# Position bias built as a block diagonal ahead of the query input, query projection in one piece, five fillers directly behind the first logits

**Trace summary.** The page is one execution under the profiler, slowest core; times in us unless marked ns, Lnnn a source line. Parts: engine busy times, 40 slices in busy tenths (PEclk is TensorE's granted clock), DMA queues, the critical chain, the costliest instruction groups (busy, mean ns, idle before and its releaser), DMA issues.

```text
span 62.2 us, 1640 instructions; the slowest of 8 cores (60.0 to 62.2 us)
## 1 busy us (share of the span) xinstructions
PE 56.2 (90%) x624; PEld 44.5 (72%) x624; DVE 37.8 (61%) x123; ACT 34.5 (55%) x94; POOL 22.3 (36%) x53
## 2 busy tenths in 40 slices
PE   4999999979999898949979989999997999999940
PEld 1373998946648687749727678888995987899930
DVE  0108407435974914895995937999930579998220
ACT  4304162053669558499787965779533388783200
POOL 5721402825848329960499228400000320000000
PEclk9999999999999999999999999999999999999999
DMA  0599999999999920000000000000000000000001
GB/s 0 123 142 298 254 287 334 338 275 319 302 342 311 374 100 0 0 11 11 0 0 0 0 0 11 5 0 0 0 0 0 0 0 0 0 11 0 0 0 42
DMA packets 2172, 6.05 MB, mean 97 GB/s; under 512 B 370, under 2 KB 1140, under 8 KB 1780
## 3 DMA queue, kind: packets, MB, share of 16 engines
q1 hardware_dynamic: 2164, 5.94, 31.7%
HBM read 5.88 MB, written 0.07 MB: 96 GB/s over the span
## 4 chain that ended last, share of the span: by engine, by line
PE 87%; ACT 6%; issue 2%; DVE 1%
PE ps L558 12%; PE ps L295 11%; PE ps L523 7%; PE ps L526 6%; PE ps L529 6%; PE ps L542 4%; PE ps L478 4%; PE ps L375 3%; PE ps L320 3%; PE ps L344 2%; PE ps L459 2%; PE ps L434 2%; PE ps L469 2%; PE ps L449 1%; PE ps L301 1%
## 5 line engine op out<-in xcount | busy, mean ns | idle before, releaser
L295 PE MATMUL ps<-const-bfloat16-1.0 128*128 128x512 bf16 x20 | 7.6, 504 | 0.8 <-PEq L1207 0.8
L758 ACT ACTIVATE tanh_f<-ps,st_half_t 128x256 f32<-128x256 f32 x16 | 7.1, 470 | 1.6 <-PE ps L529 1.0
L814 POOL TENSOR_TENSOR w_lo<-w_sb,w_hi 128x512 fp32r<-128x512 f32 x6 | 7.4, 1268 | 0.0
L523 PE MATMUL ps<-w_hi,nT_hi 128*128 128x512 f32 x16 | 6.7, 418 | 0.7 <-ACT nT_hi L625 0.7
L1129 DVE SCALAR_TENSOR_TENSOR h_f<-ps,rt_w,a_f 128x256 f32<-128x256 f32 x16 | 7.0, 476 | 0.0
L526 PE MATMUL ps<-w_lo,nT_hi 128*128 128x512 f32 x16 | 6.4, 402 | 0.0
L529 PE MATMUL ps<-w_hi,nT_lo 128*128 128x512 f32 x16 | 6.0, 392 | 0.0
L1124 DVE SCALAR_TENSOR_TENSOR a_f<-tanh_f,ps 128x256 f32<-128x256 f32 x16 | 5.9, 413 | 0.0
L625 ACT ACTIVATE hT_f<-ps 128x512 f32<-128x512 f32 (+1 forms) x8 | 4.4, 545 | 2.6 <-PE ps L542 1.6
L880 POOL TENSOR_TENSOR st_half_t<-st_ms,power 128x1 f32<-128x1 f32 x2 | 1.1, 550 | 11.9 <-DVE st_ms L1112 9.5
L295 PEld LDWEIGHTS ps<-const-bfloat16-1.0 128*128 128x128 bf16 x20 | 2.0, 114 | 3.6 <-issue 2.9
(11 more groups left out here) (220 smaller groups left out, 123.6 us busy)
## 6 DMA issues: line engine op xcount, KB each, us to landing
w_sb<-in_w SPq DMA_DIRECT2D x3, 1024.0 KB, 13.0
woutT_sb<-in_w_outT SPq DMA_DIRECT2D x1, 512.0 KB, 7.2
wq_sb<-in_w_q SPq DMA_DIRECT2D x1, 512.0 KB, 8.4
gates_sb<-in_gates SPq DMA_DIRECT2D x1, 320.0 KB, 4.4
ups_sb<-in_ups SPq DMA_DIRECT2D x1, 320.0 KB, 5.6
downs_sb<-in_downs SPq DMA_DIRECT2D x1, 320.0 KB, 6.4
wqkv_sb<-in_w_qkv SPq DMA_DIRECT2D x1, 192.0 KB, 6.4
att_sb<-in_att SPq DMA_DIRECT2D x1, 192.0 KB, 6.6
```

The source lines that it names most:

```text
L295: pe.matmul(ps[:, bank, :], ones[:, 0:P], ones, start=True, stop=True)
L523: pe.matmul(ps[:, GU_BANKS[e], :], nT_hi[:], w13_hi[:, e, :], start=True, stop=False)
L758: act.activation(tanh_f[:, e, :], ps[:, GU_BANKS[e], 0:F], ACT.Tanh, scale=st[l]["half_t"][:]).then_inc(s["tanh_f"], 1)
L814: pool.tensor_tensor(w13_lo[:, e, :], w13_sb[:, e, :], w13_hi[:, e, :].bitcast(F32), ALU.subtract).then_inc(s["w13_lo"], 1)
```

**Timings so far.**

| what | value |
|---|---|
| median of 3 runs (lowest, highest) | 64.14 us (63.4, 64.55) |
| the profiled execution: its own time | 63.92 us |
| its span on the slowest core, core 0 | 62.2 us |
| spans of the other cores | 60.0 to 62.0 us (core 2: 60.0) |
| PE busy on core 0 | 56.2 us (90%) |
| DVE, ACT, POOL busy | 37.8, 34.5, 22.3 us |
| chain that ended last, by engine | PE 87%, ACT 6%, issue 2%, DVE 1% |

**Computes.**

```python
# 1 mixture of experts on the input; its router also sees a condition for each sequence
logits = (x @ wt.T + repeat(cond @ wg.T)) / 2
y = sum_top2(softmax(logits), (leaky(x @ w_gate[e]) * (x @ w_up[e])) @ w_down[e]) + shared_expert(x)
# 2 attention of 16 heads of width 8; the softmax is over the heads; then the residual
x = x + softmax(q @ k.T * 8**-0.5, axis=heads) @ v @ w_proj + b_proj
# 3 attention of 16 heads of width 64, with one null key, a mask, and a position bias
xn = ln(x) * g_norm
q, (k, v) = xn @ Wq, xn @ Wkv
h = silu(ln(pos @ w0 + b0) * g0)
h = silu(ln(h @ w1 + b1) * g1) @ w2 + b2          # 16 values for each distance
bias = h[i - j + n - 1]                           # [heads, queries, keys]
sim = l2norm(q) * q_scale @ (l2norm(k) * k_scale).T * 8 + bias
out = ln(softmax(masked(sim)) @ v @ Wout) * g_out
# 4 a feed-forward mixture of 8 experts (router, top 2, SwiGLU), run twice; then the residual
x = x + ffn_twice(out)
```

**Change tried.**

- PE: five fillers instead of three behind the first logits, and ahead of the first `rel_center`. `rel_turn(1)` moves ahead of the output projection's centring. The second layer of the small network is added up from `rel_b` and `rel_u` in PSUM, straight into a block diagonal in bank 5, whose constant `b2` comes from a matmul with `block` and `b2_block`; one filler instead of three stands there. `bias_mm` is spread out: one group ahead of the softmax transposes, one between them, two behind them, three behind the value matmuls, one behind the projection that ends in `xgT`. `queries` are issued in one go, and the key transpose stands ahead of the first `query_squares`. `wout_center` uses banks 6 and 0.
- ACT: `rel_norm(1)` and `rel_tanh(1)` move up around the first exponential, ACT copies the block diagonal to SBUF, and the order of the weight splits and copies changes; the eighth high part moves from ACT to DVE.
- POOL: makes `rel_u` (one multiplication) ahead of `v_b`; the addition to `rel_c` is gone.
- DVE: no longer makes `rel_bd`; the addition of the key mask to the bias moves ahead of `kd`, `v_c` moves behind the first query squares, and `query_squares(1)` moves ahead of `greatest(0)`.

```diff
@@ -54,7 +54,7 @@
-WARM = {"start": 7, "gates": 3, "scores": 3, "softmax": 3}
+WARM = {"start": 7, "gates": 5, "scores": 3, "softmax": 1}
@@ -72,7 +72,7 @@
 ROW_AT, ROW_W = offsets([("null_k_row", CD), ("null_v_row", CD), ("null_bias", CH)])
-PAIR_AT, PAIR_W = offsets([("last_row", P), ("rows", ROW_W), ("b2", CH), ("b_proj_row", D)])
+PAIR_AT, PAIR_W = offsets([("last_row", P), ("rows", ROW_W), ("block", P), ("b2_block", NB * CH), ("b_proj_row", D)])
 ATT_AT, ATT_W = offsets([("wprojT", D), ("wproj", D), ("wkv", 2 * CD)])
@@ -107,7 +107,7 @@
         main_sb = sb("main_sb", [P, MAIN_W])
-        pair_sb = sb("pair_sb", [2, PAIR_W])
+        pair_sb = sb("pair_sb", [NB, PAIR_W])
         rows_sb = sb("rows_sb", [P, ROW_W])
@@ -133,8 +133,8 @@
-        def pair_at(name):
-            return pair_sb[:, PAIR_AT[name][0]:PAIR_AT[name][1]]
+        def pair_at(name, parts=2):
+            return pair_sb[0:parts, PAIR_AT[name][0]:PAIR_AT[name][1]]
@@ -311,8 +311,8 @@
                       start=False, stop=True).then_inc(s["logits"], 1)
+            warm(WARM["gates"], 7)
             rel_center(0)
-            warm(WARM["gates"], 7)
             pe.wait_ge(d["gates"], 16)
@@ -372,22 +372,35 @@
                 for hp in range(first, last):
-                    mm = pe.matmul(ps[:, 6 + hp // 4, hp % 4 * D:(hp % 4 + 1) * D], woutT_sb[:, hp, :], center[:],
+                    mm = pe.matmul(ps[:, (6, 0)[hp // 4], hp % 4 * D:(hp % 4 + 1) * D], woutT_sb[:, hp, :], center[:],
                                    start=True, stop=True)
...
             warm(WARM["scores"], 3)
+            rel_turn(1)
             pe.wait_ge(d["att"], 16)
...
             pe.wait_ge(s["b_sub"], 2)
+            pe.matmul(ps[:, 5, 0:NB * CH], pair_at("block", NB), pair_at("b2_block", NB), start=True, stop=False)
+
+            def rel_heads(t, stop):
+
+                for b in range(NB):
+                    mm = pe.matmul(ps[b * SEQ:(b + 1) * SEQ, 5, b * CH:(b + 1) * CH], t[:], main_at("rel_w2"),
+                                   start=False, stop=stop)
+                return mm
+
+            pe.wait_ge(s["rel_tanh"], 2)
+            rel_heads(rel_b, False)
+            warm(WARM["softmax"], 4)
+            pe.wait_ge(s["rel_silu"], 2)
+            rel_heads(rel_u, True).then_inc(s["rel_h_mm"], 1)
             pe.wait_ge(s["xT_b"], 1)
...
             pe.matmul(ps[:, 7, 0:D], xT_b[:], center[:], start=True, stop=False)
-            rel_turn(1)
-            warm(WARM["softmax"], 4)
@@ -401,17 +414,16 @@
             prob = b_prob[:].rearrange("p h k -> p (h k)")
+            pe.wait_ge(s["rel_bd"], 1)
+            bias_mm(0, 1)
             for g in range(AG):
...
                     mm.then_inc(s["pTb_mm"], 1)
-            pe.wait_ge(s["rel_tanh"], 2)
-            pe.matmul(ps[:, 1, 0:CH], pair_at("last_row"), pair_at("b2"), start=True, stop=False)
-            pe.wait_ge(s["rel_silu"], 2)
-            for b in range(NB):
-                mm = pe.matmul(ps[b * SEQ:(b + 1) * SEQ, 1, 0:CH], rel_c[:], main_at("rel_w2"), start=False, stop=True)
-            mm.then_inc(s["rel_h_mm"], 1)
+                if g == 1:
+                    bias_mm(1, 2)
+            bias_mm(2, 4)
             pe.wait_ge(s["v_b"], 1)
@@ -420,14 +432,13 @@
             mm.then_inc(s["ob_mm"], 1)
-            pe.wait_ge(s["rel_bd"], 1)
-            bias_mm(0, 2)
+            bias_mm(4, 7)
...
             pe.matmul(ps[:, 7, 0:D], oT_b[:], wproj_c[:], start=False, stop=True).then_inc(s["xc_mm"], 1)
-            bias_mm(2, 5)
+            bias_mm(7, SEQ // NB).then_inc(s["bias_mm"], 1)
@@ -438,7 +449,7 @@
             queries(0, 4).then_inc(s["qc_mm"], 1)
-            bias_mm(5, SEQ // NB).then_inc(s["bias_mm"], 1)
+            queries(4, HP).then_inc(s["qc_mm"], 1)
@@ -478,15 +489,13 @@
-            query_squares(0)
             pe.wait_ge(s["kd"], 1)
...
             pe.transpose(ps[:, 7, 0:P], kd[:].rearrange("p a d -> p (a d)"), ident[:]).then_inc(s["kdT_mm"], 1)
-            queries(4, 6)
+            query_squares(0)
             pe.wait_ge(s["kTb"], 2)
...
             scores(0)
-            queries(6, HP).then_inc(s["qc_mm"], 1)
             pe.wait_ge(s["v_c"], 1)
@@ -501,10 +510,11 @@
             warm(1, 5)
-            pe.wait_ge(s["wout_c"], 2)
+            pe.wait_ge(s["wout_c"], 1)
             values(0)
...
             warm(1, 2)
+            pe.wait_ge(s["wout_c"], 2)
             out_mm(0, 2)
@@ -674,14 +684,17 @@
                 act.wait_ge(s[("v_sb", "wc_mm")[i]], 1)
+                if i == 0:
+                    rel_norm(1)
                 act.activation(exp_b(i), b_prob[:, :, v], ACT.Exp).then_inc(s["b_exp"], 1)
                 if i == 0:
-                    rel_norm(1)
-            rel_tanh(1)
+                    rel_tanh(1)
             act.wait_ge(s["rows_mm"], 1)
...
             act.activation(scrap[:], row("null_k_row"), ACT.Square, accum_out=null_stat[:, 0:1]).then_inc(s["null_ss"], 1)
+            act.wait_ge(s["rel_h_mm"], 1)
+            copy(rel_bd[:].rearrange("p k h -> p (k h)"), ps[:, 5, 0:NB * CH]).then_inc(s["rel_bd"], 1)
             act.wait_ge(s["pTb_mm"], 1)
@@ -689,7 +702,7 @@
                 act.wait_ge(s["wc_mm"], c + 2)
-                copy(wout_c[:, 4 * c:4 * c + 4, :].rearrange("p c n -> p (c n)"), ps[:, 6 + c, :]).then_inc(s["wout_c"], 1)
+                copy(wout_c[:, 4 * c:4 * c + 4, :].rearrange("p c n -> p (c n)"), ps[:, (6, 0)[c], :]).then_inc(s["wout_c"], 1)
@@ -729,19 +742,18 @@
             copy(qT[:, 4:8, :].rearrange("p c t -> p (c t)"), ps[:, 6, :]).then_inc(s["qT_high"], 1)
-            split_hi(4)
             query_gain(1)
             exponential(0)
+            split_hi(4)
+            wout_copy(0)
             split_hi(5)
-            wout_copy(0)
+            exponential(1)
             wout_copy(1)
-            exponential(1)
-            split_hi(6)
             for n in range(3):
...
                 if n == 1:
-                    split_hi(7)
+                    split_hi(6)
             act.preload_act_table_set(EXP_SET)
@@ -837,6 +849,8 @@
             half_rstd(1)
+            pool.wait_ge(s["rel_tanh"], 2)
+            pool.tensor_tensor(rel_u[:], rel_t[:], rel_b[:], ALU.mult).then_inc(s["rel_silu"], 1)
             pool.wait_ge(s["v_sb"], 1)
@@ -845,7 +859,6 @@
             pool.tensor_tensor(key_bias[:], key_bias[:], main_at("causal"), ALU.add).then_inc(s["key_bias"], 1)
-            rel_silu(1)
@@ -986,18 +999,18 @@
             dve.tensor_copy(pT_b[:, 2:4, :].rearrange("p g t -> p (g t)"), ps[:, 5, 0:2 * P]).then_inc(s["pT_b_high"], 1)
-            dve.wait_ge(s["rel_h_mm"], 1)
-            dve.tensor_tensor(rel_bd[:], ps[:, 1, 0:CH].unsqueeze(1).broadcast_to([P, NB, CH]),
-                              early_at("mask_b").unsqueeze(2).broadcast_to([P, NB, CH]), ALU.mult).then_inc(s["rel_bd"], 1)
             dve.wait_ge(s["ob_mm"], 1)
...
             def split_hi(e):
-                dve.wait_ge(d_w13[0], 16)
+                dve.wait_ge(d_w13[e // (E // 2)], 16)
                 dve.tensor_copy(w13_hi[:, e, :], w13_sb[:, e, :]).then_inc(s["w13_hi_dve"], 1)
...
             def split_lo(e):
-                dve.wait_ge(s["w13_hi"], e + 1 - HIGH_DVE)
+                if e < E - 1:
+                    dve.wait_ge(s["w13_hi"], e + 1 - HIGH_DVE)
+                else:
+                    dve.wait_ge(s["w13_hi_dve"], HIGH_DVE + 1)
                 dve.tensor_tensor(w13_lo[:, e, :], w13_sb[:, e, :], w13_hi[:, e, :].bitcast(F32),
@@ -1007,9 +1020,10 @@
             dve.tensor_scalar(mk[:], ssk[:], k_floor[:], None, ALU.max).then_inc(s["k_square"], 1)
-            dve.wait_ge(s["rstd"], 1)
-            dve.scalar_tensor_tensor(v_c[:], ps[:, 4, CD:2 * CD], ln["rstd"][:], row("null_v_row"), ALU.mult,
-                                     ALU.subtract).then_inc(s["v_c"], 1)
+            dve.wait_ge(s["bias_mm"], 1)
+            dve.wait_ge(s["key_bias"], 1)
+            dve.tensor_tensor(bias[:, :, 0:SEQ], ps[:, 1, :].rearrange("p (k h) -> p h k", h=CH),
+                              key_bias[:].unsqueeze(1).broadcast_to([P, CH, SEQ]), ALU.add).then_inc(s["bias"], 1)
             dve.wait_ge(s["rk"], 1)
@@ -1071,17 +1085,15 @@
             query_squares(0)
-            dve.wait_ge(s["bias_mm"], 1)
-            dve.wait_ge(s["key_bias"], 1)
-            dve.tensor_tensor(bias[:, :, 0:SEQ], ps[:, 1, :].rearrange("p (k h) -> p h k", h=CH),
-                              key_bias[:].unsqueeze(1).broadcast_to([P, CH, SEQ]), ALU.add).then_inc(s["bias"], 1)
-
+            dve.wait_ge(s["rstd"], 1)
+            dve.scalar_tensor_tensor(v_c[:], ps[:, 4, CD:2 * CD], ln["rstd"][:], row("null_v_row"), ALU.mult,
+                                     ALU.subtract).then_inc(s["v_c"], 1)
...
             add_bias(0)
+            query_squares(1)
             greatest(0)
             less_greatest(0)
-            query_squares(1)
             scale(1)
@@ -1096,6 +1108,7 @@
```

(4 more changed lines are left out.)

**Estimate beforehand.** The prediction took the kernel as bound by PE's fixed order and short waits between PE, ACT and DVE. 64.14 - 0.6 (start) - 1.3 (query input) = 62.2 us, range 61.0 to 63.9.

**Outcome.** The edit cost 1.1% of the run time.

| what | before | after |
|---|---|---|
| median | 63.85 us (4 runs) | 64.50 us (4 runs, 64.07 to 64.83) |
| ratio to before, 95% interval | | 1.0107 (1.0064 to 1.0149) |
| the profiled execution: its own time, its span | 63.92, 62.2 us | 64.81, 63.1 us |

The change makes the kernel 1.1% slower, under the 2% at which the forecast spoke of slower. The prediction was 62.2 us, 61.0 to 63.9. Ratios leave out runs in which one die lagged or that were over 1.5% above the fastest of their kernel, so they can differ from the ratio of two medians.

The account below looks back on a forecast made before the run.

Parts of the forecast that it names:

- The start: Gates after the first logits: five unbroken fillers raise the clock earlier on all cores, saving 0.6 us on the slow ones.
- The query input: Last attention's query projection, squares and first scores: earlier start 0.56, no idle squares 0.51, reordering 0.25; together 1.3 us saved.
- The block diagonal is done ahead of it in time that PE spends on fillers or on waiting: Before the query input: making the block diagonal fits into PE's filler or waiting time; no cost was counted.
- The path from the earlier start to the query input: Between gates and query input: the start's 0.6 us was counted in full, with no wait for instructions listed.
- The clock in the gaps: PE idle behind the projection and before scores, two softmax fillers gone: lower clock costs 2 us or more, about 64.8.
- the class that it gave 0.24: Whole kernel: the measured time lies within 2% of the time before, chance 0.24.

**Why the prediction was wrong.**

The forecast was 62.2 us from 64.14, by 0.6 us at the start and 1.3 us behind the query input. The change measured 64.50 us, ratio 1.0107 (1.0064 to 1.0149). The gains came; the main cause that they did not show in the time is that PE stood still for up to 1.48 us in the middle of the value matmuls of the first attention, waiting for its own instructions. A slower way to the softmax took 0.74 us more, and in three of four runs a low clock on one core did the rest.

- **The start, forecast at 0.6 us: held, at 0.4.** In the profile all eight cores now have the upper clock by the gates, and the slowest core begins the key projection at 12.41 us instead of 13.09. Put into the old kernel alone it gave a ratio of 0.9936 (0.9900 to 0.9972), 0.4 us. In the six profiled kernels with five fillers 47 of 48 cores had the upper clock there; with three fillers, 8 of 16.
- **The query input, forecast at 1.3 us: held.** From the output projection of the first attention to the value matmuls of the last the kernel took 10.74 to 11.10 us before and 9.63 after on four cores, 1.1 to 1.5 us less; 9.85 to 10.14 on three more. The projection follows the start of its input by 0.42 us instead of 0.93, and ACT's second squares, idle for 0.51 us before, wait no more.
- **"The block diagonal is done ahead of it in time that PE spends on fillers or on waiting": this step failed.** It wasn't free. ACT does the norm of the small network ahead of the first exponential and its tanh ahead of the second, and PE has the residual's matmuls and a piece of the bias ahead of the transposes of the probabilities. From the key projection to those transposes it takes 5.97 us instead of 5.23, on every core. With that order turned back and the block diagonal kept it was 5.23 again. The sum lacked this term of 0.74 us.
- **The path from the earlier start to the query input was taken as free of anything but the work: this failed too, and it is the main cause.** PE needs its next block of 256 instructions in the middle of the value matmuls of the first attention, and the 16 KB transfer that brings it shares the DMA engines with the weights, 95% busy with data. On four of eight cores PE stood for 0.5 to 1.48 us there, and went on 2.3 to 2.4 us after the transfer had started. No row that the forecast used had such a stop, though core 4 of the old kernel had one of 1.03 us. With the last two loads (2 MB) issued later, the transfer started at 15.1 to 16.8 us instead of 16.5 to 18.7, no core stopped, and the median fell from 64.50 to 63.07 us. The ratio to the old kernel was 0.9761 (0.9695 to 0.9826), from the two fastest runs. Not all of this need be the stops. Of the four runs three had no low clock, 62.18, 62.47 and 63.67 us; the changed kernel has one such run, 64.07. They are 1.9, 1.6 and 0.4 us faster. Late loads were no gain in a kernel without stops: the old kernel with the new start had 0.9936 without them and 0.9998 with them.
- **The clock in the gaps, named as the way to the other side at 64.8 us: it came, on one core at a time.** In three of four runs one core fell to the lower level for a stretch; in 32 runs of the old kernel with recorded clocks this came once. In the profile it fell behind 3.30 us in which PE was busy for 2.40; the centring of the output weights then took 3.5 us instead of 2.05. Three other cores were busy for 2.39 to 2.40 us in that stretch as well and kept their clock, so what picks the core isn't shown. Three fillers more, in gaps of PE, brought the ratio from 1.0107 to 0.9969 (0.9909 to 1.0028), with the stops still there, and the low clock came in 2 of 10 runs. The forecast gave 0.09 to a time over 2% longer, which did not come; the 1.1% that did lies in the class that it gave 0.24. The Trainium skill, "TensorE: Matmul & The Clock Gate", Part 1, has the two levels, 1.2 and 2.4 GHz, set by how busy the engine has been. The levels agree with the granted clock of 1.00 and 0.51 here; how busy the engine was in this one stretch does not tell core 0 from the three others.

The account of core 3, without the clock, against core 0 of before, each the slowest of its kind: the key projection 1.44 us earlier, the softmax order 0.74 later, up to the value matmuls 0.13 later, in them 1.77 later (1.48 of it the stop), behind the query input 1.47 earlier; together 0.3 earlier, and the spans are 61.9 and 62.2. The low clock on core 0 then makes the slowest span 63.1. So in the changed kernel the stops and the softmax order keep the change from being faster, and the clock makes it slower. With the new start taken out, the loss needs no clock: the kernel had a ratio of 1.0123 (1.0053 to 1.0193), and in its profile, where no core's clock fell, the slowest core lost 0.87 us up to the value matmuls and 0.73 in them, and won 1.11 behind the query input.

What stays open: how much each is worth in the mean of many runs, since no form of the changed kernel with neither stops nor a low clock was had in more than three runs; whether the order of the softmax is worth its 0.74 us in time, as that run's times were scattered by the clock and 0.41 us was spent again further down; and why the clock falls on one core and not on its neighbours.

**What to carry to other kernels.**

Where many small matmuls run while large loads fill the DMA engines, look in the timelines of all cores for "issue" gaps inside a group of equal instructions, and in the DMA view for instruction transfers: a block of code can be the load that comes last. Loads that are needed late may then be better issued late, if nothing in another engine's order asks for them early: here that was 1.4 us less in the changed kernel and nothing gained in the old one. And work put ahead of a softmax's exponential, or into gaps that held fillers, can have a price of its own, here 0.74 us in the order of ACT and PE, and perhaps in the clock. When one core of eight behaves oddly, see whether another core did the same work without it before taking the work as the cause.

**What the runs showed of the hardware.**

- A 16 KB transfer of PE's instructions took 0.9 to 1.4 us itself in the changed kernel, and where PE waited for it, PE went on 2.2 to 2.5 us after it started. Counting instructions, an estimate from the timelines, the one that PE waited for started 3.8 to 5.7 us after PE had entered the block before, with the DMA engines full of data; with 2 MB of loads issued later it was 1.3 to 3.6 us, and for the third transfer of the changed kernel, with the DMA engines almost idle, 0.9 to 1.1 us. The 256 instructions between last 6.3 us here, so whether PE stops depends on tenths of a microsecond, and on the core.
- The spans of the eight cores of the old kernel differ by 2.2 us with the same program, as much as the starts of their key projection (10.87 to 13.09 us). A core's clock rises at 3.6 to 6.8 us in the changed kernel, with five fillers behind the logits; with three it rose at 3.7 and 5.0 us on two cores and only at 8.7 to 9.5 on the four others whose rise the trace records.
- The lower clock on one core lengthened one group of 16 matmuls from 2.05 to 3.5 us. What that costs the run depends on whether the core is then the slowest: the three runs of the changed kernel with it took 64.20 to 64.83 us, the one without 64.07; with three fillers more the two with it took 65.6 and 65.8, where the median was 64.08.
